# Local and ALiBi attention: one value projection, mask and query sums on quarters of the array, another order of work in a unit

## What was changed

- `bank0` and `bank1` become one PSUM tensor `pair`, so that one instruction can read from both.
- Local values are projected once, into bank 5. `take_values` copies them three times: all to `v_odd`, the lower 64 partitions to the lower 64 of `v_even`, the upper 64, one tile further, to the upper 64. Three memsets clear the first tile of the upper half of `v_even`.
- In `v_even` the two blocks of keys stand the other way round. For even blocks the scores are therefore written in two parts of 64 columns, and the mask is rolled to match.
- The mask is four matmuls of 64 x 64 on quarters of the array instead of two of 128 x 128. The sums of query squares run in one go over four quarters, the halves into bank 0 and bank 1, and one logarithm reads both.
- The square of the query, and in ALiBi the projection and the sums of squares too, move one step ahead (u + 3; `slots` starts at -3). Steps are named functions and their order in a slot is new on every engine. Sum and reciprocal have a semaphore (`win_summed`) in place of `link`.

The last piece of the diff is the order on ScalarE in a local layer.

```diff
-        bank = [ctx.enter_context(nc.psum_tensor(f"bank{i}", [128, 512], F32)) for i in range(8)]
+        pair = ctx.enter_context(nc.psum_tensor("pair", [128, 2, 512], F32))
+        bank = [pair[:, i, :] for i in range(2)]
+        bank += [ctx.enter_context(nc.psum_tensor(f"bank{i}", [128, 512], F32)) for i in range(2, 8)]
...
-                    pe.matmul(bank[2 + half][:, :], ident_bf[:, :], mask[:, 512 * half:512 * half + 512],
-                              start=True, stop=True)
+                    for hd in range(2):
+                        lo, to = 64 * hd, 64 * side(hd, half)
+                        pe.matmul(bank[2 + half][to:to + 64, :], ident_bf[lo:lo + 64, lo:lo + 64],
+                                  mask[lo:lo + 64, 512 * half:512 * half + 512], start=True, stop=True)
...
-                return lambda j: [(0, lambda lo: k[lo:lo + 64, 64 * j:64 * j + 128])]
+                def parts(j):
+                    if j % 2:
+                        return [(0, lambda lo: k[lo:lo + 64, 64 * j:64 * j + 128])]
+                    return [(0, lambda lo: k[lo:lo + 64, PAD + 64 * j:PAD + 64 * j + 64]),
+                            (64, lambda lo: k[lo:lo + 64, 64 * j:64 * j + 64])]
...
-                        last = pe.matmul(bank[5 * piece - 10][:, 128 * t:128 * t + 128],
-                                         tokens(b, 128 * t - 64 * (piece - 2), 128), w,
+                        last = pe.matmul(bank[5][:, 128 * t:128 * t + 128], tokens(b, 128 * t, 128), w,
                                          start=True, stop=True)
...
+            def query_sums(u):
+                pe.wait_ge(sem("win_sq"), W.at("win_sq", u, 1))
+                pe.wait_ge(sem("win_turned"), W.at("win_turned", u, 1))
+                if u:
+                    pe.wait_ge(sem("win_log"), W.at("win_log", u))
+                for k in range(4):
+                    for half in range(2):
+                        for hd in range(2):
+                            lo, to, j = 64 * hd, 64 * side(hd, half), 4 * half + k
+                            last = pe.matmul(bank[half][to:to + 64, k:k + 1], a["sq"][lo:lo + 64, 0, 64 * j:64 * j + 64],
+                                             head_sum[lo:lo + 64, lo:lo + 1], start=True, stop=True)
...
-                nc.scalar.activation((v_odd if odd else v_even)[u % 3][:, :, :],
-                                     bank[0 if odd else 5][:, :].rearrange("p (i c) -> p i c", i=TB), ACT.Copy) \
+                tiles = bank[5][:, :].rearrange("p (i c) -> p i c", i=TB)
+                nc.scalar.activation(v_odd[u % 3][:, :, :], tiles, ACT.Copy)
+                nc.scalar.activation(v_even[u % 3][0:64, :, :], tiles[0:64, :, :], ACT.Copy)
+                nc.scalar.activation(v_even[u % 3][64:128, 1:, :], tiles[64:128, 0:TB - 1, :], ACT.Copy) \
                   .then_inc(sem("win_v_read"), 1)
...
+            for s in slots(W):
+                on(W, transposed, s, 0)
+                on(W, square, s + 2, 1)
+                on(W, query_log, s + 2)
+                on(W, transposed, s, 1)
+                on(W, exps, s + 1, 0)
+                on(W, exps, s + 1, 1)
+                on(W, key_log, s + 2)
+                on(W, key_root, s + 2)
+                on(W, square, s + 3, 0)
+                on(W, take_values, s + 2)
+                on(W, query_root, s + 2)
```

More of the change, by code:

```diff
@@ new lines, in heads, with add, sums, inverse @@
+            def heads(u):
+                win_heads(dve, W, a, u)
+            def add(u):
+                win_add(dve, W, u, lambda b: nc.vector.scalar_tensor_tensor(
+                    x[:, b, :], bank[6][:, :], gate(6, b), x[:, b, :], ALU.mult, ALU.add))
+            def sums(u, half):
+                win_sums(dve, W, a, u, half)
+            def inverse(u, half):
+                win_inverse(dve, W, a, u, half)
+            for s in slots(W):
+                on(W, heads, s - 1)
+                on(W, bias, s + 1, 0)
+                on(W, maxes, s + 1, 0)
+                on(W, bias, s + 1, 1)
+                on(W, add, s - 1)
+                on(W, maxes, s + 1, 1)
+                on(W, sums, s + 1, 0)
+                on(W, query, s + 2)
+                on(W, inverse, s + 1, 0)
+                on(W, sums, s + 1, 1)
+                on(W, inverse, s + 1, 1)
```

358 lines of the change are left out of this document (173 added, 185 removed).

## The program it belongs to

```python
def _L3_attn_ref(x, ...):                       # ALiBi
    q, k, v = x @ wq.T, x @ wk.T, x @ wv.T      # to heads of 64 channels
    q, k = _rmsnorm(q, q_norm_w), _rmsnorm(k, k_norm_w)
    attn = q k / 8 + slope * rel, -inf where rel > 0 or rel < -16
    return (softmax(attn) v) @ wo.T

def _layer(x, ...):                             # local, two layers
    h = shift_token(x)
    q, k, v = split(h @ wqkv)                   # 8 heads of 64
    q, k = rotary_xpos(l2norm(q) * qs, l2norm(k) * ksc)
    # blocks of 64 queries see their own block and the one before
    sim = 8 q k, -max where i < j, i > j + 64, or no key
    x = x + (softmax(sim) v) @ wo
    ...                                         # feed-forward
```

## Where the time went without the edit

| | us |
|---|---|
| median of 3 runs | 1561.17 |
| lowest, highest | 1560.61, 1563.86 |
| profiled execution | 1561.6 |
| its span, first to last instruction | 1559.8 |
| busy: TensorE, VectorE, ScalarE, GpSimd | 1301.9, 1053.9, 828.5, 633.8 |

### Profiler output for the unedited kernel

The page is one execution under the profiler, slowest core; times in us unless marked ns, Lnnn a source line. Parts: engine busy times, 40 slices in busy tenths (PEclk is TensorE's granted clock), DMA queues, the critical chain, the costliest instruction groups (busy, mean ns, idle before and its releaser), DMA issues.

```text
span 1559.8 us, 27297 instructions
## 1 busy us (share of the span) xinstructions
PE 1301.9 (83%) x10130; PEld 767.7 (49%) x10162; DVE 1053.9 (68%) x2453; ACT 828.5 (53%) x2033; POOL 633.8 (41%) x611
## 2 busy tenths in 40 slices
PE   7874076679999999996788888877999969999968
PEld 5222076535555555553245455443666634666633
DVE  3475711369999999994337777755777744777743
ACT  4661011146656656664566666644676743666652
POOL 1130055346655655662002222214776711667620
PEclk8986569779999999999999999987999989999999
DMA  8001134410000000002000000000000000000000
GB/s 299 1 25 30 52 99 167 138 44 1 1 1 1 1 1 1 1 1 94 0 1 2 1 2 2 1 2 28 2 1 2 2 0 0 2 2 2 2 1 28
DMA packets 20866, 40.64 MB, mean 26 GB/s; under 512 B 4051, under 2 KB 13787, under 8 KB 20094
## 3 DMA queue, kind: packets, MB, share of 16 engines
q1 hardware_dynamic: 18686, 37.15, 6.9%
q0 software_dynamic: 2048, 1.74, 0.5%
HBM read 33.17 MB, written 6.55 MB: 25 GB/s over the span
## 4 chain that ended last, share of the span: by engine, by line
PE 37%; DVE 30%; ACT 20%; issue 9%; DMA 1%; another core or an unknown queue 1%; POOL 1%; SPq 0%; ACTq 0%; DVEq 0%; POOLq 0%
DVE soft L1208 7%; DVE bank L1197 5%; ACT win_soft_local L1447 5%; PE bank L1440 5%; PE bank L1746 4%; ACT win_soft_alibi L1447 3%; PE bank L1968 3%; DVE rope_part L1188 3%; PE bank L194 2%; ACT win_softT_alibi L1455 2%; PE bank L1412 2%; PE bank L1422 2%; DVE rope_part L1187 2%; PE bank L202 2%; PE bank L693 2%
## 5 line engine op out<-in xcount | busy, mean ns | idle before, releaser
L1142 ACT ACTIVATE soft<-bank,neg_max 128x512 f32<-128x512 f32 (+3 forms) x256 | 133.0, 534 | 124.8 <-DVE neg_max L1197 123.5
L1482 POOL TENSOR_TENSOR win_soft_alibi<-win_soft_alibi,win_inv_alibi 128x384 f32<-128x384 f32 x64 | 52.9, 826 | 219.1 <-DVE win_inv_alibi L1466 219.1
L1264 POOL TENSOR_TENSOR rope_part<-rope_part,rope_tab 128x512 f32<-128x512 f32 x64 | 82.3, 1285 | 145.0 <-DVE rope_part L1188 144.9
L1910 POOL TENSOR_TENSOR win_part<-win_part,scaled_tab 128x512 f32<-128x512 f32 x64 | 81.2, 1269 | 143.1 <-DVE win_part L1865 143.1
L1208 DVE TENSOR_SCALAR soft<-soft,exp_inv 128x128 f32<-128x128 f32 (+1 forms) x192 | 137.5, 769 | 2.3
L1197 DVE CUSTOM_DVE_ANT_0 bank<-bank,att_mask 128x512 f32<-128x512 f32 (+3 forms) x256 | 118.5, 512 | 5.8 <-PE bank L1070 5.8
L1154 ACT ACTIVATE softT<-bank 128x512 f32<-128x512 f32 x160 | 93.5, 611 | 25.1 <-PE bank L1084 25.1
L1084 PE MATMUL bank<-ident,soft 128*128 128x128 f32 x640 | 99.2, 278 | 1.8 <-ACT softT L1154 1.8
L1070 PE MATMUL bank<-k_rope,q_rope 64*128 64x128 f32 (+3 forms) x512 | 96.9, 476 | 2.2 <-POOL k_rope L1269 2.2
L1447 ACT ACTIVATE win_soft_local<-bank,win_neg_max_local,rq 128x128 f32<-128x128 f32 x256 | 96.1, 464 | 4.7 <-DVE win_neg_max_local L1875 4.7
L1084 PEld LDWEIGHTS bank<-ident,soft 128*128 128x128 f32 x640 | 73.8, 141 | 49.6 <-issue 42.4
(11 more groups left out here) (334 smaller groups left out, 3320.9 us busy)
## 6 DMA issues: line engine op xcount, KB each, us to landing
moe_w<-in_moe_w SPq DMA_DIRECT2D x8, 960.0 KB
y_tok<-in_moe_w SPq DMA_DIRECT2D x8, 960.0 KB
y_dram<-zeros SPq DMA_DIRECT2D x8, 256.0 KB
htok_dram<-htok SPq DMA_DIRECT2D x2, 1024.0 KB
y_tok<-y_dram SPq DMA_DIRECT2D x8, 256.0 KB, 5.0
att_w<-in_att_w SPq DMA_DIRECT2D x1, 1536.0 KB, 8.4
att_w<-in_local_w SPq DMA_DIRECT2D x1, 1536.0 KB, 8.8
wmod<-in_wmod SPq DMA_DIRECT2D x1, 1152.0 KB, 7.6
```

Source lines behind the costliest of these rows:

```text
L1142: nc.scalar.activation(soft[par][:, hd, TILE_AT[t]:TILE_AT[t] + keys(t)], score_bank(u, s, hd)[:, at:at + keys(t)], ACT.Exp, scale=-1.0, b ...
L1264: nc.gpsimd.tensor_tensor(rope_part[2 * piece + 1][:, :], rope_part[2 * piece + 1][:, :], rope_tab[:, 2 * piece + 1, :], ALU.mult).then_in ...
L1482: nc.gpsimd.tensor_tensor(a["soft"][u % 2][:, js, :], a["soft"][u % 2][:, js, :], a["inv"][:, u % 2, js].unsqueeze(2).to_broadcast([128, 4 ...
```

## A guess before measuring

Before: an ALiBi ring across engines, 7.25 us, and TensorE's work in local layers, 11.07. Gains of 41 in ALiBi plus 37 in local layers less 0.4 for memsets make 77.6, giving 1484 us; range 1476 to 1521.

## On the chip

The kernel now needs 5.5% less time.

| | before | after |
|---|---|---|
| median, us | 1562.23 (4 runs, 1560.61 to 1563.86) | 1477.26 (4 runs, 1470.13 to 1483.31) |
| profiled execution, its span | 1561.6, 1559.8 | 1483.3, 1481.5 |
| ALiBi, from one addition to the next | 7.25 | 5.74 |
| ALiBi, first to last addition (32 units) | 224.1 | 177.8 |
| local layer, from one addition to the next | 11.07 | 9.56 and 9.97 in turn |

After over before is 0.9454 (95% interval 0.9429 to 0.9479): 85 us faster by the medians, 78 by the profiled executions. The three stages named lost 79.6 us between their first and last additions; the rest of the program is the same code but for the filling of these stages. Its sum went from 1018.4 to 1032.5 us over the traces of all kernels of this study. The first four runs of after lie 13 us apart.

What follows compares the result with a forecast made beforehand.

Steps and rivals of the forecast that it cites:

- TensorE's ring of 5.75: ALiBi: addition, values, square sums, scores, turnings and output close a loop of 5.75 us; 5.8 a unit was taken.
- VectorE's of about 5.7: ALiBi: reciprocal, divide, turning, output, addition, maximum, sum, query and sum close a loop of about 5.7 us.
- 1 for filling: ALiBi: 1 us taken off the full steps' gain of 42 for one more slot of filling, leaving 41.
- The ring through GpSimd, 9.57: Local layers: query and key products, first divide and key close a loop of 9.57 us, the longer one; unit 9.6.
- the one through the key, 9.50: Local layers: key, mask, scores, turnings, projection, query sums, copy, exponentials, log and root close a loop of 9.50 us.
- the third copy of values: Local layers, ScalarE: at most 0.6 us, hidden while ScalarE waits for the next unit's turnings.
- The three emptying steps: Local layers: the last three of a layer's 15 steps gain 1.1 us together (estimate, 0 to 3).
- the three memsets: Ahead of the mask's conversion: three more clearings cost 0 to 1.1 us, taken as 0.4.
- Rival 2: Local layers: short matmul passes cost 29 ns each, scores 1.5 and sums 1.0; 1518 us; chance 0.12.
- Rival 1: Local layers: the key lands behind GpSimd's second divide, making the unit 10.57; 1510 us; chance 0.21.
- Rival 3: Local layers: TensorE, no longer full, falls to the 1.2 GHz clock; 1750 us, slower than before; chance 0.04.
- Rival 4: Both stages keep their pace because some old ring survives the change; 1560 us; chance 0.03.

Runs made afterwards that it cites:

- thin_max: The changed kernel with both ALiBi maxima on VectorE taken over every sixth column only; 1476.2 us, 0.9473 of before, ALiBi step 5.74.
- root_ahead: The changed kernel with ScalarE's root of the query sums put ahead of the three copies of values in the local layers; 1469.3 us, 0.9438 of before.
- more_sums: root_ahead with the first 8 of the 32 short passes of the local query sums issued once more; 1506.1 us, 0.9640 of before.
- old_order: The changed kernel with local steps of TensorE, ScalarE and VectorE back in the previous order, new arithmetic kept; 1565.8 us, 1.0056 of before.
- two_values: The changed kernel with its one local value projection issued twice; 1471.0 us, 0.9446 of before.
- thin_product: root_ahead with GpSimd's first product of the query in the local layers taken over 256 of 512 columns; 1483.2 us, 0.9491 of before.

## Review

### Why the prediction was right, point by point

**ALiBi, 41 predicted, 46.3 measured.** The step was forecast at 5.8, from TensorE's ring of 5.75 (its terms as listed add up to 5.76) and VectorE's of about 5.7, and is 5.74. The ring is the one forecast, through the addition, and thin_max confirms that it binds and not VectorE's work. The term of the full steps was right: 42 forecast, 28 steps of 1.51 measured, 42.1. What was mis-sized is the end: the forecast takes off 1 for filling, but the last three steps, for which it had nothing, gained 4.2 (21.15 to 16.99, with the clock at 0.50 in the last step of before and at 0.75 and 0.86 in the last two of after).

**Local layers, 37 predicted, 33.3 measured.** The ring through GpSimd, 9.57, is the measured 9.56 of every other unit, and the one through the key, 9.50, is 9.56 (its terms add up to 9.49; in root_ahead the key starts 8.87 after the last one's end and takes 0.69). The step that failed is the third copy of values, which "lies in the time in which ScalarE waits for the next unit's turnings". ScalarE does have that cover (it idles 0.62 and 1.03 us there in after), but the query's root stands behind the copies in its queue, and GpSimd waits for the root. Copies and root close a ring over two units of 19.53, 9.77 a unit instead of 9.57; that is 2.4 us a layer, and root_ahead takes it out. The three emptying steps gave 1.0 a layer, as forecast (1.1), and that is luck: they took 18.7 us with 6.35 of it at a clock of 0.50, and 16.8 in layer 0 of root_ahead, where the clock held. The 0.4 for the three memsets was not measured by itself.

**Short passes.** Taken side by side, 58 ns for four: scores 1.05 and sums 0.57 forecast. The scores take 1.03 to the first turning (1101.94 to 1102.97), the sums 0.57 (1104.41 to 1104.98). Rival 2, 29 ns a pass, is refuted. The Trainium skill, TensorE: Matmul & The Clock Gate, "Wait — 56ns, not 53.3ns?", has no two matmul starts closer than about 25 ns; the trace disagrees for passes on different quarters, 32 of which start within 0.57 us, 18 ns each on the mean.

**Sum and range.** 77.6 predicted, 78.3 in the profiled pair; that the two errors, +5 in ALiBi and -4 in the local layers, cancel is luck, and so is that the profiled run meets the forecast: its untouched rest was one of the longest seen, and the median lies 7 below. 1477.3 is inside 1476 to 1521, near its low end.

**Rival 1** was nearly true. Its margin was put at 0.17 us and is 0.10; its price at 1.00 us a step and is 0.99 (more_sums). With sums of query squares 0.14 longer root_ahead takes 1506, near the rival's 1510; after itself was not run with them. The Trainium skill, SBUF — State Buffer, "Who interferes with whom", names the condition, two SBUF inputs on VectorE while GpSimd reads SBUF; the trace agrees on both sides (1.57 with two, 0.69 with one in PSUM). **Rival 3**, the clock, did not come in the full steps of after, where it is 1.00 although TensorE idles 15 of 120 us. It came in its emptying steps (0.50), in 15 steps of old_order and in the three long ones of more_sums. **Rival 4** is refuted by both steps.

**What was not foreseen** is what each part is worth: the new arithmetic in the old order (old_order) loses, the saved projection buys nothing in the new one (two_values). The prediction priced them together, so its sum could not show it. The new order with the old mask and sums was not run; more_sums shows only that sums 0.14 longer would cost 0.99 a step.

### What to carry to other kernels

When a unit's time is a ring through several engines, count the ring and not the busy time: 0.96 us of TensorE work went in and out of these units for nothing, while 0.14 us in the wrong place cost 0.99. Before moving work, list what stands behind a step in its queue (here a 0.3 us root behind three copies) and which engine waits for that. Where VectorE and GpSimd run side by side, look for VectorE instructions with two SBUF operands on the ring; one operand moved to PSUM took the jump away.

### What the runs showed of the hardware

- A VectorE instruction with two SBUF operands that comes within 0.02 us after GpSimd's start of a 1.04 us divide lasts 1.57 instead of 0.69, ending 0.55 after the divide; the divide that finds the key running takes 1.49 instead of 1.04. The loss jumps with the order in which the two start: 0.00 at 0.10 us ahead, 0.99 at 0.02 behind, and 0.60 at 0.29 behind (thin_product).
- Less work on GpSimd (0.63 us a unit) made 23 of 24 local steps 0.60 us longer by that lock, 14 us in all.
- Matmul passes on four quarters of the array run side by side: 32 with one column take 0.57 us to the next matmul, 18 ns each, and 0.64 with their tail, where before 16 on two quarters took 0.63.
- The granted clock fell to 0.50 in old_order after a stretch in which TensorE was busy for 0.17 of 2 us, and to 0.56 over 7 us in one step of more_sums; in other steps of both the same waits left it at 1.00.
- The same code in the stages before, between and behind took 1018 to 1032 us of the span from trace to trace, while full steps of the units at a clock of 1.00 repeated within about 0.02 us.
